# Band attention and its norms by 512-column chunks, and two reorderings in the feed-forward part

**Profiler page.** The page is one execution under the profiler, slowest core; times in us unless marked ns, Lnnn a source line. Parts: engine busy times, 40 slices in busy tenths (PEclk is TensorE's granted clock), DMA queues, the critical chain, the costliest instruction groups (busy, mean ns, idle before and its releaser), DMA issues.

```text
span 996.7 us, 17642 instructions
## 1 busy us (share of the span) xinstructions
PE 822.9 (83%) x5004; PEld 530.4 (53%) x5004; DVE 755.4 (76%) x2830; ACT 600.3 (60%) x1515; POOL 486.2 (49%) x375
## 2 busy tenths in 40 slices
PE   5667778787787877767868999998986999999987
PEld 3524455555554545446625666666433766666633
DVE  1938899999999999722258999998236899999523
ACT  3665545455554555426576788777634777877652
POOL 4003677767777776853024555553034455555100
PEclk9677999999999999987998999999988999999989
DMA  6600000000000000000000000000000000000001
GB/s 216 186 0 0 1 2 1 0 1 0 0 0 0 0 0 0 1 1 0 1 0 1 1 0 0 0 0 1 0 1 0 2 0 0 0 0 1 1 1 42
DMA packets 17692, 11.55 MB, mean 12 GB/s; under 512 B 6083, under 2 KB 16749, under 8 KB 17517
## 3 DMA queue, kind: packets, MB, share of 16 engines
q1 hardware_dynamic: 15932, 11.02, 3.5%
q10 hardware_dynamic: 1712, 0.01, 0.1%
HBM read 9.98 MB, written 1.05 MB: 11 GB/s over the span
## 4 chain that ended last, share of the span: by engine, by line
PE 37%; DVE 25%; ACT 20%; issue 14%; POOL 1%; DVEq 1%; DMA 1%; SPq 0%; ACTq 0%; POOLq 0%
PE PS L915 26%; DVE arena L1497 12%; ACT arena L821 8%; PE PS L1195 4%; ACT arena L684 4%; PE PS L919 4%; DVE nmx L1623 3%; DVE arena L1591 2%; PE PS L1162 2%; DVE cand L1479 2%; ACT arena L834 1%; ACT rstd L577 1%; DVE PS L1483 1%; ACT rstd L580 1%; DVE arena L1593 1%
## 5 line engine op out<-in xcount | busy, mean ns | idle before, releaser
L684 ACT COPY arena<-PS 128x512 f32<-128x512 f32 x256 | 131.8, 599 | 143.3 <-PE PS L915 143.3
L438 POOL TENSOR_TENSOR arena<-arena 128x1024 f32<-128x1024 f32 x64 | 151.0, 2359 | 113.1 <-DVE arena L1497 113.1
L915 PE MATMUL PS<-ZA,ZB 64*128 64x512 f32 x512 | 132.9, 635 | 80.1 <-DVE arena L1497 54.6
L1497 DVE SCALAR_TENSOR_TENSOR arena<-PS,thr,arena 128x1024 f32<-128x1024 f32 x128 | 158.5, 1279 | 26.5 <-ACT arena L684 23.7
L821 ACT ACTIVATE arena<-PS,nmx 128x192 f32<-128x192 f32 x256 | 103.7, 431 | 35.0 <-DVE nmx L1623 35.0
L915 PEld LDWEIGHTS PS<-ZA,ZB 64*128 64x128 f32 x512 | 51.1, 192 | 121.4 <-issue 121.4
L495 POOL TENSOR_TENSOR arena<-arena 128x512 f32<-128x512 f32 x64 | 64.6, 1010 | 100.2 <-ACT arena L798 97.4
L501 POOL TENSOR_TENSOR arena<-arena,rr 128x512 f32<-128x512 f32 x32 | 52.4, 1638 | 87.7 <-ACT rr L811 87.7
L438 POOL TENSOR_TENSOR rotL<-arena 128x1024 f32<-128x1024 f32 x32 | 75.4, 2357 | 2.8
L915 PE MATMUL PS<-wqkv_s,hc 128*128 128x512 f32 (+1 forms) x160 | 67.7, 536 | 8.5 <-ACT arena L798 3.2
L1640 DVE TENSOR_SCALAR arena<-arena,rinv 128x192 f32<-128x192 f32 x256 | 68.0, 329 | 1.1
(11 more groups left out here) (205 smaller groups left out, 1938.8 us busy)
## 6 DMA issues: line engine op xcount, KB each, us to landing
rot_s<-in_rotary SPq DMA_DIRECT2D x1, 2048.0 KB
wqkv_s<-in_L_ffn_wqkv SPq DMA_DIRECT2D x1, 1536.0 KB
x_tok<-in_L_attn_x SPq DMA_DIRECT2D x4, 256.0 KB, 4.3
rotL<-in_L_ffn_wq SPq DMA_DIRECT2D x1, 1024.0 KB, 7.6
out<-x_tok SPq DMA_DIRECT2D x4, 256.0 KB, 2.3
wmod_s<-in_L_wmod SPq DMA_DIRECT2D x2, 384.0 KB, 5.5
w_s<-in_L_ffn_w SPq DMA_DIRECT2D x1, 682.0 KB
arena<-in_L_ffn_expert_down SPq DMA_DIRECT2D x1, 512.0 KB, 9.4
```

Source lines behind the costliest of these rows:

```text
L438: nc.gpsimd.tensor_tensor(out, a, b, ALU.add).then_inc(added_ready, 1)
L684: A.copy(head_s[2 * p + j][:, n * CH:(n + 1) * CH], bank(2 * j + n)).then_inc(pair_ready, 1)
L915: return nc.tensor.matmul(o, w, m, start=start, stop=stop)
L1497: V.scalar_tensor_tensor(out=head_s[h], in0=PS[:, 2 * j * CH:2 * (j + 1) * CH], scalar=thr[:, u, h:h + 1], in1=head_s[h], op0=ALU.is_ge, o ...
```

**Timings so far.**

| what | us |
|---|---|
| median of 3 runs (lowest to highest) | 995.97 (993.62 to 997.11) |
| profiled execution | 998.5 |
| its span | 996.7 |
| PE busy | 822.9 (83%) |
| DVE busy | 755.4 (76%) |
| ACT busy | 600.3 (60%) |
| POOL busy | 486.2 (49%) |
| 432 to 491, norm 2 and band attention: PE / ACT / DVE busy | 46.62 / 27.82 / 13.24 of 59 |
| 491 to 500, norm 3: PE / ACT / DVE busy | 8.02 / 7.00 / 2.71 of 9 |
| 500 to 511, norm 4: PE / ACT / DVE busy | 7.36 / 10.99 / 4.97 of 11 |
| 700 to 750, most of the feed-forward part of layer 0: PE / ACT / DVE busy | 44.45 / 26.84 / 14.53 of 50 |

**Task.**

```python
h = _layernorm(x, axis=-1) * (1 + ca) + sa          # norm "2"
qkv = h @ W_qkv + b_qkv
q, k, v = jnp.split(qkv, 3, axis=-1)
scores = jnp.einsum('bid,bjd->bij', q, k) / scale
scores = scores * _band_mask(T, ATTN_SPAN, x.dtype)[None, :, :]
out = jnp.einsum('bij,bjd->bid', scores, v)          # no softmax
x = x + ga * _layer_norm(out, ln_w, ln_b)            # norm "3"
h = _layernorm(x, axis=-1) * (1 + cb) + sb           # norm "4"
...
for l in range(DEPTH):                               # two layers, on h
    x = x + local_attention(...) @ wo
    h = (h - mu) / jnp.sqrt(var + 1e-05) * lg + lb
    h = h @ w1 + b1
    a, g = jnp.split(h, 2, axis=-1)
    x = x + (a * jax.nn.gelu(g, approximate=False)) @ w2 + b2
```

**Modification.** The band attention takes 512 tokens at once. The scale and shift of norm 2 and the factor of the scores go into the projection weights and biases; the value weights and their bias are centred, so that norm 3 needs no deviations. Norms 2, 3 and 4 have their own semaphores, banks and buffers and are interleaved by chunks with the band attention and with the first tile of layer 0. Norm 2's first chunk stands inside the last expert round. The last tile's expert weights are multiplied on DVE from PSUM in two halves, where ACT copied and POOL multiplied them. In the feed-forward part the last norm's chunk comes ahead of the activations, and the next layer's first tile is projected, rotated and squared inside the loop. The diff, cut:

```diff
+            wv = wqkv1_s[:, 2 * D:4 * D].rearrange("p (a d) -> p a d", a=2)
+            step(V.tensor_reduce(vmean[:, :], wv, AX_X, ALU.add))
+            step(V.tensor_scalar(vmean[:, :], vmean[:, :], -1.0 / D, None, ALU.mult))
+            V.tensor_tensor(wv, wv, vmean[:, :].unsqueeze(2).to_broadcast([P, 2, D]), ALU.add).then_inc(centred_ready, 1)
...
+            V.tensor_scalar(wqkv1_s[:, 0:D], wqkv1_s[:, 0:D], mod[:, 7:8], band_scale, ALU.mult, ALU.mult)
+            V.tensor_scalar(wqkv1_s[:, D:3 * D], wqkv1_s[:, D:3 * D], mod[:, 7:8], None, ALU.mult).then_inc(shift_ready, 1)
...
+            def mid_squares(n, c):
+                act.wait_ge(cen_of[n], START + c + 1)
+                act.wait_ge(var_of[n], START + c)
+                A.activation(mid_sq[n], mid_dev[n], ACT.Square).then_inc(sq_of[n], 1)
+
+            def mid_inv_std(n, c):
+                act.wait_ge(var_of[n], START + c + 1)
+                act.wait_ge(nrm_of[n], START + c)
+                A.activation(mid_std[n], mid_var(n, c), ACT.Ln, bias=eps_c[:, 0:1]).then_inc(ln_of[n], 1)
+                act.wait_ge(ln_of[n], START + c + 1)
+                A.activation(mid_std[n], mid_std[n], ACT.Exp, scale=-0.5).then_inc(std_of[n], 1)
...
+            pe.wait_ge(ln_of[2], START + 1)
             turn_quad(NT - 1, 1, 0)
+            mid_deviations(2, 1)
+            project_q(0)
+            project_k(0)
+            project_values(0)
+            mid_means(2, 1)
+            band_scores(0)
+            band_values(0)
             turn_quad(NT - 1, 1, 1)
-            experts_out(NT - 1, False, 7)
+            mid_means(3, 0)
+
+            project_q(1)
+            project_k(1)
+            project_values(1)
+            experts_out(NT - 1, False, True)
+            mid_deviations(2, 2)
+            band_scores(1)
+            mid_deviations(4, 0)
+            mid_means(2, 2)
+            band_values(1)
+            mid_means(4, 0)
+            mid_means(3, 1)
...
+                    project_q(3)
+                    project_k(3)
+                    project_values(3)
+                    band_scores(3)
+                    mid_deviations(4, 2)
+                    project_qk(base + 1, 1)
+                    band_values(3)
+                    mid_means(4, 2)
+                    mid_means(3, 3)
...
                 squares_of((n5 + 2,))
                 scaled_ht(1)
                 inv_stds((n5 + 2,))
+                squares_of((n5 + 3,))
                 scaled_ht(2)
+                inv_stds((n5 + 3,))
...
-                    if l < LAYERS - 1 and i == 3 * NC - 2:
+                    if l < LAYERS - 1 and i == 5:
                         first_two(l + 1, (za_done, START + NC * l + 1))
+                    if l < LAYERS - 1 and i == 9:
+                        squares(base + NT, 2)
...
                     if i == 0:
-                        squares_of((n5 + 3,))
-                    if i == 2:
-                        inv_stds((n5 + 3,))
                         scaled_ht(3)
                 if l < LAYERS - 1:
                     exp_and_ln()
+                    inv_norms(base + NT)
...
+                deviations_of_z(3)
                 for i in range(3 * NC):
                     up(i)
                     if i == 0:
-                        deviations_of_z(3)
-                    if i == 1:
-                        mean_squares(5 + l, (3,))
+                        mean_squares(2 + l, (3,))
+                    if l < LAYERS - 1 and i == 7:
+                        project_qk(base + NT, 0, l + 1, 2)
...
+                    if l < LAYERS - 1 and i == 8:
+                        dve.wait_ge(rot_ready, START + l + 2)
+                        rotate(base + NT, 0, (0,), 2)
+                    if l < LAYERS - 1 and i == 9:
+                        rotate(base + NT, 0, (1,), 2)
+                        add_parts(base + NT)
```

More of the change, by code:

```diff
@@ L243, in build @@
         hv = sb("hv", [P, TILE])
[L244 to L247, removed]
+        q1 = sims
+        k1 = wmod_s[:, :, :].rearrange("p a b -> p (a b)")[:, 0:2 * CH].rearrange("p (u t) -> p u t", u=2)
+        v1 = downT[:, :].rearrange("p (u j d) -> p u j d", u=2, j=CT)
+        sc = sb("sc", [P, 2, CT, TILE + SPAN])
+        gl = sb("gl", [P, 2])
+        bqk = sb("bqk", [P, 2])
+        vmean = sb("vmean", [P, 2])
         sq2 = carve(0 * NE, 2 * INNER)
@@ L322, in build, with mid_var @@
         ms_bank = (6, 7, 6, 3)
-        dev_banks = {n: ((0, 1, 2, 3) if n < 5 else (4, 5, 0, 2)) for n in range(5 + LAYERS)}
-        var_banks = {n: ((4, 5, 4, 5) if n < 5 else (7, 3, 1, 3)) for n in range(5 + LAYERS)}
+        dev_banks = {n: ((0, 1, 2, 3) if n < 2 else (4, 5, 0, 2)) for n in range(2 + LAYERS)}
+        var_banks = {n: ((4, 5, 4, 5) if n < 2 else (7, 3, 1, 3)) for n in range(2 + LAYERS)}
+        mid_dev = {2: bank(7), 3: bank(3), 4: bank(6)}
+        mid_sq = {2: sq_s[:, 0, :], 3: sq_s[:, 1, :], 4: h2[:, 0, :]}
+        mid_std = {2: rstd[:, 0, :], 3: rstd[:, 1, :], 4: h2[:, 1, :]}
+        def mid_var(n, c):
+            return bank(2) if n == 3 else bank(5) if (n, c) == (2, 0) else bank(0)
         def dev_bank(c):
@@ L716, in _ @@
             rounds(act, peer)
[L717 to L756, removed]
             def shift_into(dst, off, ready):
@@ L834, in copy_oT @@
                     A.copy(oT[:, :, :], bank(6).rearrange("p (a b) -> p a b", a=INNER // P)).then_inc(oT_ready, 1)
[L836 to L839, removed]
+                if l == 0:
+                    mid_squares(2, 1)
+                    bias_q(0)
+                    mid_inv_std(2, 1)
+                    mid_squares(3, 0)
+                    mid_inv_std(3, 0)
+                    bias_q(1)
+                    mid_squares(2, 2)
+                    mid_squares(4, 0)
+                    mid_inv_std(2, 2)
+                    mid_squares(3, 1)
+                    mid_inv_std(4, 0)
+                    mid_inv_std(3, 1)
+                    scaled_z(0)
+                    first_two(0, (zin_ready, START + 1))
+                    bias_q(2)
+                    mid_squares(2, 3)
+                    mid_squares(4, 1)
+                    mid_inv_std(2, 3)
+                    mid_squares(3, 2)
+                    mid_inv_std(4, 1)
+                    mid_inv_std(3, 2)
+                    squares(base)
+                    shifted(base + 2, 0, 2 * TILE)
+                    scaled_z(1)
+                    bias_q(3)
+                    mid_squares(4, 2)
+                    inv_norms(base)
+                    mid_squares(3, 3)
+                    mid_inv_std(4, 2)
+                    mid_inv_std(3, 3)
+                    scaled_z(2)
+                    mid_squares(4, 3)
+                    copy_kT(base, 0)
+                    mid_inv_std(4, 3)
+                    scaled_z(3)
+                    act.wait_ge(zin_ready, START + NC)
+                else:
+                    shifted(base + 2, 0, 2 * TILE)
+                    copy_kT(base, 0)
+                    act.wait_ge(za_done, START + NC * l)
                 squares(base + 1)
@@ L988, in _ @@
             norm(1, lambda c: chunk_of(XT, c))
+            pe.wait_ge(centred_ready, START + 1)
+            pe.wait_ge(ln_ready, START + 2 * NC)
+            mm(bank(5)[:, 0:1], wqkv1_s[:, 0:D], mod[:, 6:7])
+            mm(bank(5)[:, 1:2], wqkv1_s[:, D:2 * D], mod[:, 6:7])
+            mm(bank(5)[:, P:P + D], hc[:, 0, :], wqkv1_s[:, 2 * D:3 * D]).then_inc(shift_ps, 1)
             def key_scores(t, u, first=False):
@@ L1041, in turn_quad, with experts_out @@
                 ins.then_inc((turnA_ps, turn_ps)[g], 1)
-            def experts_out(t, held=True, b=4):
+            def experts_out(t, held=True, last=False):
                 pe.wait_ge(hidw_ready, t + (START + 1))
@@ L1048, in experts_out @@
                 for e in range(EB):
-                    ins = mm(bank(b, TILE), up_s[:, e, :], hidw[:, e * P:(e + 1) * P], e == 0, e == EB - 1)
+                    if last and e == EB // 2:
+                        pe.wait_ge(hidw_ready, START + NT + 1)
+                    ins = mm(bank(4, TILE), up_s[:, e, :], hidw[:, e * P:(e + 1) * P], e == 0, e == EB - 1)
                 ins.then_inc(eout_ps, 1)
@@ L1056, in _, with mid_deviations, mid_means @@
             pe.wait_ge(spread_ready, START + 4)
+            def mid_deviations(n, c):
+                if n == 2:
+                    pe.wait_ge(x2_done, START + CT * (c + 1))
+                    pe.wait_ge(nrm_of[2], START + c)
+                else:
+                    pe.wait_ge(x3_done, START + c + 1)
+                    pe.wait_ge(zin_ready, START + c)
+                mm(mid_dev[n], center[:, :], chunk_of(XT, c)).then_inc(cen_of[n], 1)
+            def mid_means(n, c):
+                pe.wait_ge(sq_of[n], START + c + 1)
+                if n == 3:
+                    pe.wait_ge(score_ready, START + 2 * c + 2)
+                elif n == 4 or c >= 2:
```

(221 more changed lines are left out.)

158 lines of the change are left out of this document (86 added, 72 removed).

**Forecast.** Between the experts and the first local-attention layer the kernel was taken as bound by latency, not by an engine. Savings of 32 + 10 + 8 - 1 - 1 = 48 us gave 948 us, range 932 to 966.

**Outcome.** The edit saved 3.9% of the run time.

The changed kernel took 956.25 us (median of 4 runs, 955.12 to 958.2), the kernel before 995.66 (993.62 to 997.11): a ratio of 0.9608, 95% interval 0.9584 to 0.9631.

The account below looks back on a forecast made before the run.

Parts of the forecast that it names:

- That this stretch is bound by latency: Last threshold product to first row maximum of layer 0: latency-bound, 61 us instead of 93, 32 us saved.
- 4, 44 and 12: Band part: 4 us turning and summing last experts, 44 us for four chunks, 12 us for the last chunk's tail.
- 11 us, 44 us for four chunks: Band part: eight 512-column products of 0.95 us and 3 us of score and context tiles make each chunk 11 us.
- 4, 11 and 12: Band part: 4 us turning and summing last experts, 11 us for one chunk, 12 us for the last chunk's tail.
- The last norm ahead of the activations: Feed-forward part: moving the last norm ahead saves 5 us a layer, 10 in all.
- this stall of 7 us goes: Feed-forward part: the 7 us ScalarE stall from function-table switches (Ln, Exp, Gelu again) disappears in each layer.
- Gelu would begin some 2 us later: Feed-forward part: with the last norm ahead, Gelu starts some 2 us later, leaving 5 us saved a layer.
- The next layer's first tile inside the loop: Between layers: projection, rotation and squares done earlier take 8 us off 13, less 1 us of Gelu-loop stalls.
- 1 us for the folding of the weights early on: Early in the kernel: folding the weights adds about 1 us.
- The way to a slower kernel: Band part: fixed engine order prevents overlap, 23 us a chunk, about 1001 us; slower by over 0.3% given chance 0.03.
- 5 us for the insertions into the Gelu loop: Feed-forward part, in the slower-kernel case: the insertions hold the Gelu loop by 5 us.
- 32, 10 and 7 and 1 lost: Savings: 32 us band part, 10 last norms, 8 less 1 between layers; 1 us lost to folding weights.

**Why the prediction was off where it was.**

Forecast were 948 us, 48 saved; measured were 956.25 us, 39.4 saved. **The main cause of the gain is the band attention with its norms in 512-column chunks that overlap on the engines.** With the feed-forward part put back as it was, the band pipeline alone took 967.9 us against 996.8 before, 28.9 us. With the same work but the chunks one after another on every engine, and the first tile of layer 0 behind them, the kernel took 1006.6 us, 50 more than the changed one and 9.9 more than the kernel before, which does overlap its tiles of 128 tokens. Wide chunks, folded weights and the dropped centring bring nothing by themselves; what they leave is a chain of matrix product, ScalarE and VectorE steps, which pays only when another chunk fills the waits. What the order would bring without them was not run. From the experts' last threshold product to the first row maximum of layer 0, TensorE's idle time fell from 22.2 to 9.7 us and its busy time from 70.9 to 55.7, so less work on TensorE has a share in the gain that is not separated from the order's.

- **That this stretch is bound by latency, and what it would give.** Right in kind, too large in size. From the end of the last threshold product of the experts to the first row maximum of layer 0 the forecast had 61 us for 93 (its terms, 4, 44 and 12, add up to 60); it was 65.4 (67.9 from the product's start). The step that failed is "11 us, 44 us for four chunks", which is TensorE's work without a wait: the traces show 13.2, 17.6 and 15.3 us from one chunk's residual to the next, 46.1 us for three intervals where the forecast had 33. ScalarE's order is behind a part of it: the bias of q stood behind the scaling of norm 4 and six copies (it starts at 456.65 us, after its product had been issued at 452.05), TensorE stood idle for 2.91 us before the values' projection of chunk 2, and the products after it ran at half speed (1.91 us for a product that takes 1.02 elsewhere). With that bias moved up for two chunks the kernel took 953.2 us, and the stretch 63.7 us from the product's start instead of 67.9, 61.2 from its end. That this is nearly the forecast is in part luck: the three intervals still took 13.2, 13.1 and 16.8 us, 43.1 in all, while what lies ahead of the first residual and behind the last took 18.1 us, where the forecast had 4, 11 and 12. Why a chunk without that wait takes 13 us and not 11 stays open.
- **The last norm ahead of the activations, forecast at 10 us for both layers.** The second step that failed: "this stall of 7 us goes" took all of ScalarE's stall for time of the kernel. With that norm alone put back, the feed-forward stretches took 44.5 and 43.7 us against 42.5 and 41.0, so the move is worth 4.8 us; against the trace of the kernel before it is 7.2. Most of the stall lay under TensorE's own products; TensorE waited 3.10 us for it and 2.67 us ahead of the third step in the changed kernel. What was gained is mostly the slow stretch behind the old gap, with the norm put back 5.19 us in layer 0 for products that take 3.60, and 6.56 us in the kernel before. That Gelu would begin some 2 us later held: 8.4 us after the last residual of the attention, 5.9 before. The time of the kernel with the norm put back, 964.6 us, is 8.3 above that of the changed one, and its trace 9.9 longer; 3.8 us of that lie ahead of the change's place, in a program that is the same, and stay open.
- **The next layer's first tile inside the loop, 8 less 1 us.** The seam between the layers went from 13.0 to 5.0 us, as forecast. The loop paid 1.7 us for it (44.5 us with the tile inside, 42.9 without, both with the last norm late), so 6.3 us net. Between those two kernels, which differ in the tile's place alone, the seam went from 11.8 to 5.0 us, 5.2 net, and the medians differ by 3.35.
- **1 us for the folding of the weights early on.** Not seen: the last threshold product came 1.9 us earlier than before. Over the kernels run here, that instruction lies between 427.5 and 431.6 us, so a microsecond can't be read there.
- **The way to a slower kernel,** a fixed order that keeps chunks from overlapping at 23 us each and 1001 us in all, is not what this program does, but its price was near: with the chunks in series they took 23.3 to 26.5 us each, and the kernel 1006.6. Its 5 us for the insertions into the Gelu loop were 1.7.

By the cuts of the traces before and after, the terms were 27.6, 7.2 and 6.3 us and 1.9 gained early on, where the forecast had 32, 10 and 7 and 1 lost. Both large terms were too high, and so the time came out in the upper half of the stated range, 932 to 966 us.

**What to carry to other kernels.**

A chain of norms and small products like this one is worth cutting into a few wide chunks only together with an order that interleaves them; the same chunks in series took 50 us more. When a stall of one engine is to be removed, read what the engine that sets the end does meanwhile: of ScalarE's 7 us, TensorE felt 3. In an interleaved order, the step that the busiest engine waits for belongs ahead of work that nobody waits for yet, and a gap on TensorE can cost twice: behind the 2.91 us in the band part the next products took nearly double their time.

**What the runs showed of the hardware.**

Gaps of 1.8 to 3.1 us on TensorE were several times followed by products at half speed: 2.09 us against 1.14 for a 512-column product in the kernel with the chunks in series (the serial kernel), 1.91 against 1.02 in the changed one. The mean granted clock was 0.67 over 445 to 530 us of the serial kernel, against 0.91 over 442 to 496 us of the changed one. Durations between the two were rare (1.67 us once in the serial kernel's chain). The length of the gap alone didn't decide: after 2.67 us ahead of the third feed-forward step eight records took 3.64 us, the full speed, in the changed kernel, and 5.03 us in layer 1 of the serial kernel, where that step has the same program; after 3.10 us, with the last norm late, they took 5.19 us in one kernel and 6.56 in another. The two speeds agree with the Trainium skill, page "TensorE: Matmul & The Clock Gate", section "What's actually happening", by which a gate sets TensorE's clock to 1.2 or 2.4 GHz by how busy it has been.

A table load of ScalarE took 1.28 us everywhere, and ahead of the first Gelu the next activation began 1.29 us after the load's start (684.66 to 685.95 us); the one ahead ended 0.02 us before it. The Trainium skill, page "ScalarE: Activation LUTs", section "What ACT_TABLE_LOAD costs", has the same 1283 ns and adds a drain of about 1380 ns to each switch. No such drain is seen on ScalarE's timeline here, where a switch in mid-stream cost 1.3 us; the measurement decides.
